# Another order for the start and the end of the first phase of a two-layer convolution and attention kernel on eight cores

## The chip, the cores and the metric

The kernel runs on the 8 NeuronCores of one Trainium2 chip. Each core works on one image of the batch and exchanges nothing with the others. The metric is device time in microseconds, of the slowest core. Names of engines: PE is TensorE, DVE is VectorE, ACT is ScalarE, POOL is GpSimd, SP is SyncE, which only issues transfers here.

## The reference, cut to what matters

```python
# layer 0, x is (8, 128, 128, 128): image, channel, row, column
e = depthwise_conv3x3(x + position_field, conv_w) + conv_b
xf = tokens(e)                                   # (16384, 128) for an image
xf = (xf - mean) * rsqrt(var + 1e-5) * ln_g + ln_b
q, k, v = split(xf @ qkv_w.T)                    # q and k through relu, 8 heads of 16
context = einsum('bhnd,bhne->bhde', k, v)        # a sum over all 16384 tokens
out = einsum('bhnd,bhde->bhne', q, context) / (q . k_sum)
x1 = untokens(out @ proj_w.T + proj_b) + x
# layer 1: channel attention, a depthwise conv of v, an FFT branch (rfft2, weights from gelu), two gates
```

The change touches layer 0 alone, from the convolution to the context.

## The kernel before, in words

An image has 128 rows of 128 pixels. It is worked in 32 steps of 4 rows (512 pixels); two steps make a pair of 8 rows (a piece). The kernel is one block in which each engine's program is written out by hand; engines wait for each other by semaphores. `skewed` sets the order inside a phase: for i = 0, 1, 2, ... every listed stage (lag, f) is called with t = i - lag.

The **first phase** makes the convolution, the normalised tokens, k and q, and sums the context. For a pair of steps ACT makes a seed, one tap of the convolution (`make_seed`, L848; L842 and L844 for the two halves of pair 0). DVE adds seven taps on it: for pair 0 in 14 instructions of 4 rows (`first_taps`, L1106), for the others in 7 of 8 rows (`add_tap`, L1091). PE adds the middle tap, and the position field through a product with stored patches, and centres each pixel over the channels (`center`, L613 to L616). ACT squares and takes the root of the variance (`square_up`, L856, L860), DVE inverts the root (`invert`, L1137) and normalises (`normalize`, L1143). PE turns the tokens (`turn_normed`, L625), ACT scales them (`scale_shift`, L867), PE makes k (`make_k`, L634) and q (`make_q`, L641), ACT takes relu of both (L873, L878), and PE adds k times tokens to the context (`add_context`, L647). DVE's order for an odd step t = 2n+1 is tap 3 of pair n, invert, tap 4, normalize, tap 5, tap 0 of pair n+1, tap 6, and then `take_weights(t)`. ACT's `make_seed` has lag 2 and `square_up` lag 7, so that the seeds of pairs 0, 1 and 2 stand ahead of the first `square_up`. The seed of pair n also waits until the taps of pair n-2 are done, as they share a buffer.

The **setup** comes with it. SP issues, in this order: the taps' weights, the first five rows of x, the next four, `conv_b` and `parity` (both 1 KB or less), `squares` (ten constant matrices, 640 KB), piece 1 of x, thirteen weights of 64 KB, nine small arrays, and then pieces 2 to 15 of x (L491). POOL issues the patches (L1349), four at once and then one for each centred step. DVE builds a small matrix of taps from `parity` and `conv_b` (L1032 to L1034), PE multiplies it (L584), and DVE cuts the result in two parts, the patch weights (L1037 to L1043): all of it ahead of the first tap. The weights arrive untransposed; PE turns them into four banks of PSUM (L588), DVE copies them to SBUF (L1054, L1056) and subtracts (L1058), PE makes three small products from them (`prepare`, L596 to L599), which DVE copies (L1062 to L1067).

At the **end of the first phase** DVE copies the context (L1149, L1150), PE turns it (L654) and multiplies it (L656), and the second phase reads it out with q (`read_out`, L666). The later phases (attention out, FFT branch, the second convolution and the gates) are not touched.

## Time and profile before

| | us |
|---|---|
| median of 3 runs | 847.67 (847.26 to 848.26) |
| the profiled execution's own time | 847.35 |
| its span, from the first to the last instruction, core 7 | 845.8 |
| spans of the eight cores | 843.6 to 845.8 |

The profile is of the slowest core. Times in it are microseconds from the start of the span. A queue has the letter q after its engine, as SPq; PEld is the load of PE's weights, which overlaps products. In brackets behind an instruction stands how long its engine was idle before it, and what ended this.

### The profile page before, as it was taken

The numbers are of one execution on the slowest core, as the hardware profiler recorded it, in microseconds if no ns is written. First come the engines' busy times: TensorE is split into PE (matmuls) and PEld (weight loads), VectorE is DVE, ScalarE is ACT, GpSimd is POOL, SyncE is SP. The second block draws the span as 40 slices with busy tenths as digits, with TensorE's granted clock in tenths as the row PEclk, the third lists the DMA queues.
The fourth block names the chain that finished last, engine by engine and source line by source line (L and its number), as shares of the span: only waits on it lengthen the run. The fifth ranks groups of instructions, "written<-read, shape, count | busy, mean of one in ns | idle before, by whom it ended". The sixth has DMA issues, their size and how long they took to land.

```text
span 845.8 us, 15985 instructions; the slowest of 8 cores (843.6 to 845.8 us)
## 1 busy us (share of the span) xinstructions
PE 732.4 (87%) x4479; PEld 601.4 (71%) x4479; DVE 706.4 (84%) x1003; ACT 448.5 (53%) x1015; POOL 395.8 (47%) x303
## 2 busy tenths in 40 slices
PE   0489999999799999988989899999798888788686
PEld 0478888888689999977888788888455455455353
DVE  2989999993388888878999999996898788788885
ACT  1156667666165566643454534445765556466433
POOL 1000100000032323313556555655299999999998
PEclk9989999999799999997999999999999989999978
DMA  7872112220044444543000000002545555565233
GB/s 174 226 182 51 47 44 50 51 52 1 1 161 165 187 171 168 188 162 101 1 1 2 1 1 1 2 2 76 171 145 165 179 163 174 162 180 169 76 112 125
DMA packets 61701, 86.46 MB, mean 102 GB/s; under 512 B 6568, under 2 KB 24624, under 8 KB 61616
## 3 DMA queue, kind: packets, MB, share of 16 engines
q1 hardware_dynamic: 57008, 77.05, 28.3%
q0 software_dynamic: 4608, 8.39, 4.1%
q8 instruction: 40, 0.66, 0.3%
q14 instruction: 45, 0.37, 0.1%
HBM read 43.47 MB, written 25.17 MB: 81 GB/s over the span
## 4 chain that ended last, share of the span: by engine, by line
PE 46%; DVE 25%; issue 14%; POOL 10%; ACT 3%; DMA 2%; SPq 0%; DVEq 0%; POOLq 0%; ACTq 0%
DVE ring L1014 6%; POOL ring L1398 4%; PE bank L614 4%; DVE ring L1288 4%; DVE ring L1013 4%; PE bank L666 4%; POOL ring L1392 4%; PE bank L647 3%; PE bank L634 3%; PE bank L616 3%; PE bank L641 3%; PE bank L718 3%; PE bank L577 3%; PE bank L578 3%; PE bank L579 3%
## 5 line engine op out<-in xcount | busy, mean ns | idle before, releaser
L1078 DVE SCALAR_TENSOR_TENSOR ring<-plane_a,taps,ring 128x1024 f32<-128x1024 f32 x97 | 175.4, 1810 | 34.9 <-POOL ring L1392 30.4
L1091 DVE SCALAR_TENSOR_TENSOR ring<-plane_a,taps,ring 128x1024 f32<-128x1024 f32 x105 | 132.9, 1278 | 5.8 <-PE bank L616 3.9
L1358 POOL TENSOR_TENSOR ring_r<-ring,ring_r 128x512 fp32r<-128x512 f32 x31 | 39.9, 1287 | 141.9 <-ACT ring_r L893 141.9
L577 PE MATMUL bank<-ring_r,weights_high 128*128 128x512 f32 x160 | 91.1, 569 | 6.4 <-DVE ring L1316 3.9
L1349 POOL DMA_DIRECT2D ring_r<-in_patches x32 | 17.1, 536 | 168.0 <-PE bank L616 167.1
L730 PE MATMUL bank<-squares,ring 128*128 128x128 f32 x512 | 70.2, 284 | 13.6 <-DVE ring L1281 10.2
L1370 POOL TENSOR_TENSOR ring<-ring 128x260 f32<-128x260 f32 x32 | 25.5, 798 | 109.9 <-DVE ring L1288 109.9
L730 PEld LDWEIGHTS bank<-squares,ring 128*128 128x128 f32 x512 | 63.4, 196 | 17.9 <-issue 17.8
L741 PE MATMUL bank<-ring,squares 128*128 128x260 f32 x256 | 67.2, 408 | 8.9 <-DVE ring L1288 8.7
L1398 POOL TENSOR_TENSOR ring<-ring 128x512 f32<-128x512 f32 x31 | 66.8, 2156 | 0.0
L578 PE MATMUL bank<-ring_r,weights_low 128*128 128x512 f32 x160 | 65.6, 410 | 0.0
L579 PE MATMUL bank<-ring_r,weights_high 128*128 128x512 f32 x160 | 65.1, 407 | 0.0
L797 PE MATMUL bank<-squares,ring 128*128 128x128 f32 x256 | 37.7, 294 | 29.6 <-DVE ring_r L1322 29.6
L797 PEld LDWEIGHTS bank<-squares,ring 128*128 128x128 f32 x256 | 34.5, 204 | 40.6 <-issue 39.5
L1385 POOL TENSOR_TENSOR ring<-ring 128x512 f32<-128x512 f32 x31 | 59.7, 1926 | 6.6 <-POOL ring L1382 6.6
L741 PEld LDWEIGHTS bank<-ring,squares 128*128 128x128 f32 x256 | 48.6, 199 | 19.9 <-issue 13.5
L997 ACT ACTIVATE ring<-bank 128x512 f32<-128x512 f32 x32 | 19.1, 597 | 82.2 <-POOL ring L1385 68.4
L614 PE MATMUL bank<-ring,plane_a 128*128 128x128 f32 x256 | 57.4, 307 | 0.0
L1392 POOL TENSOR_TENSOR ring<-ring 128x1024 f32<-128x1024 f32 x15 | 49.0, 3264 | 17.6 <-ACT ring L969 17.6
L1382 POOL TENSOR_TENSOR ring<-ring 128x512 f32<-128x512 f32 x31 | 52.8, 1703 | 2.3
L577 PEld LDWEIGHTS bank<-ring_r,weights_high 128*128 128x128 f32 x160 | 32.4, 202 | 30.2 <-issue 28.3
L1288 DVE TENSOR_TENSOR ring<-ring,bank 128x260 f32<-128x260 f32 x128 | 45.8, 421 | 7.6 <-ACT ring L936 5.2
(162 smaller groups left out, 2032.8 us busy)
## 6 DMA issues: line engine op xcount, KB each, us to landing
ring<-x_scratch SPq DMA_DIRECT2D x64, 256.0 KB, 3.1
ring_r<-in_patches POOLq DMA_DIRECT2D x32, 256.0 KB, 3.0
x_scratch<-ring SPq DMA_DIRECT2D x32, 256.0 KB, 2.0
plane_b<-ring SPq DMA_DIRECT2D x32, 256.0 KB, 2.3
x_low_scratch<-ring_r SPq DMA_DIRECT2D x32, 256.0 KB, 2.5
ring_r<-x_low_scratch SPq DMA_DIRECT2D x32, 256.0 KB, 4.8
ring<-plane_b SPq DMA_DIRECT2D x32, 256.0 KB, 4.5
out<-ring SPq DMA_DIRECT2D x32, 256.0 KB, 3.1
```

The source lines that it names most:

```text
L577: mm(out, left[0], right[1], start=True, stop=False)
L578: mm(out, left[1], right[0], start=False, stop=False)
L579: return mm(out, left[0], right[0], start=False, stop=True)
L614: mm(o, plane_a[:, t * ROWS + k + PE_TAP // 3, PE_TAP % 3:PE_TAP % 3 + W], ring[:, center_tap, 0:128], start=False, stop=False)
L730: last = mm(bank[:, i, k * 128:(k + 1) * 128], flat(slot)[:, k * 128:(k + 1) * 128], square("col_fwd"), start=True, stop=True)
L741: last = mm(bank[:, 2 + i, 0:4 * KW], square(m), ring[:, slot, 0:4 * KW], start=True, stop=True)
L797: last = mm(bank[:, 1, k * 128:(k + 1) * 128], flat(y_in(t))[:, k * 128:(k + 1) * 128], square("col_inv"), start=True, stop=True)
L1078: ins = v.scalar_tensor_tensor(out=eight(slots), in0=tap_rows(t // 2, own[m]), scalar=taps[:, own[m]:own[m] + 1], in1=eight(slots if m els ...
L1091: v.scalar_tensor_tensor(out=eight(parts(n)), in0=tap_rows(n, own[m]), scalar=taps0[:, own[m]:own[m] + 1], in1=eight(parts(n) if m else se ...
L1288: last = v.tensor_tensor(ring[:, prod(t, i), 0:4 * KW], ring[:, spec_x(xs), 0:4 * KW], bank[:, ss, 0:4 * KW], ALU.mult)
L1392: g.tensor_tensor(pair(convs_v(n)), pair(convs_v(n)), pair(tap_v(n)), ALU.add).then_inc(seeded_v, 1)
L1398: g.tensor_tensor(flat(y_out(t)), flat(y_out(t)), flat(base(t)), ALU.add).then_inc(y_done, 1)
```

## The change

It moves work in the setup and at the end of the first phase. DVE makes the seven taps of step 0 (the first half of pair 0) ahead of the patch weights. `conv_b` and `parity` are issued by POOL, ahead of the patches. Of `squares` only the two matrices that are needed first are loaded early; the other eight follow the thirteen weights. PE turns the weights behind `center(1)` in place of ahead of `center(0)`, into banks 3 to 6 in place of 2 to 5, and `prepare` stands behind `center(2)`. ACT copies the turned weights (L894, L895 of the changed kernel), behind its first `square_up`; DVE only subtracts, behind the last tap of pair 1 (`take_weights(3)`), and takes the three small products at `take_weights(4)`. At the end, k of the last two steps is made in one go, and q of steps 30 and 31 is made behind the last part of the context, on PE and on ACT alike.

```diff
--- before.py
+++ after.py
@@ -428,6 +428,7 @@
         small_pe = sem("small_pe")
         small_chain = sem("small_chain")
         weights_chain = sem("weights_chain")
+        weights_set = sem("weights_set")
         gram_chain = sem("gram_chain")
         ksum_done = sem("ksum_done")
 
@@ -480,9 +481,10 @@
                 eng.wait_ge(s, STEPS // len(sems) * 16)
 
         block = ctx.enter_context(nc.Block())
-        n_setup = 2 + (len(VECTORS) - 1) + 2 + len(WEIGHTS)
+        n_setup = 3 + (len(VECTORS) - 1) + 2 + len(WEIGHTS)
 
         nat = plane_b[:, H - len(WEIGHTS):H, :]
+        turned_weights = bank[:, 3:7, :].rearrange("p a (k n) -> p (a k) n", n=128)
 
         @block.sync
         def _(sp):
@@ -499,13 +501,12 @@
 
             sp.dma_start(taps0[:, :], w["conv_w"].rearrange("c o a b -> c (o a b)")).then_inc(taps_in, 16)
             load_rows(slice(0, ROWS + 1), x_first)
+            sp.dma_start(squares[:, 0:2, :], squares_d[:, 0:2, :]).then_inc(squares_in, 16)
             load_rows(slice(ROWS + 1, PIECE + 1), x_in[0])
-            load_vector("conv_b", patch_set)
-            sp.dma_start(parity[:, :], parity_d).then_inc(patch_set, 16)
-            sp.dma_start(squares[:, :, :], squares_d).then_inc(squares_in, 16)
             load_piece(1)
             for i, name in enumerate(WEIGHTS):
                 sp.dma_start(nat[:, i, :], w[name]).then_inc(loads, 16)
+            sp.dma_start(squares[:, 2:, :], squares_d[:, 2:, :]).then_inc(loads, 16)
             sp.dma_start(head_of[:, :], head_of_d).then_inc(loads, 16)
             sp.dma_start(head_cols, head_cols_d).then_inc(loads, 16)
             for name in VECTORS:
@@ -583,16 +584,21 @@
             pe.wait_ge(patch_chain, 2)
             mm(bank[:, 7, 384:512], spread[:, :], square("center"), start=True, stop=True).then_inc(patch_made, 1)
 
-            pe.wait_ge(loads, 16 * n_setup)
-            for i in range(len(WEIGHTS)):
-                last = nc.tensor.transpose(bank[:, 2 + i // 4, (i % 4) * 128:(i % 4 + 1) * 128],
-                                           nat[:, i, :], square("ident"))
-            last.then_inc(pe_ready, 1)
+            def turn_weights(t):
+
+                if t != 1:
+                    return
+                pe.wait_ge(loads, 16 * n_setup)
+                for i in range(len(WEIGHTS)):
+                    last = nc.tensor.transpose(bank[:, 3 + i // 4, (i % 4) * 128:(i % 4 + 1) * 128],
+                                               nat[:, i, :], square("ident"))
+                last.then_inc(pe_ready, 1)
+
             def prepare(t):
 
-                if t:
+                if t != 2:
                     return
-                pe.wait_ge(dve_ready, 3)
+                pe.wait_ge(dve_ready, 2)
                 mm(bank[:, 7, 256:257], head_of[:, :], scale8[:, :], start=True, stop=True)
                 mm(bank[:, 7, 0:128], ctx_x[:, :], weight("v0"), start=True, stop=True)
 
@@ -648,7 +654,10 @@
                               start=t == 0 and k == 0, stop=t == STEPS - 1 and k == 3)
                 last.then_inc(ctx_added, 1)
 
-            skewed([(2, last_two_at_once(turn_normed)), (0, center), (0, prepare), (3, add_context), (2, make_k), (2, make_q)])
+            skewed([(2, last_two_at_once(turn_normed)), (0, center), (0, turn_weights), (0, prepare), (3, add_context), (2, last_two_at_once(make_k)),
+                    (2, before(STEPS - 2, make_q))])
+            make_q(STEPS - 2)
+            make_q(STEPS - 1)
 
             pe.wait_ge(small_dve, 1)
             nc.tensor.transpose(bank[:, 6, 0:128], ctx_x[:, :], square("ident")).then_inc(small_pe, 1)
@@ -877,7 +886,19 @@
                 done(act, q_made, t)
                 op(rows_of(inner_b, t), four(bank[:, 5, :]), ACT.Relu).then_inc(q_done, 1)
 
-            skewed([(9, last_two_at_once(scale_shift)), (7, square_up), (2, make_seed), (9, finish_k), (9, finish_q)])
+            def keep_weights(t):
+
+                if t:
+                    return
+                act.wait_ge(pe_ready, 1)
+                op(weights[:, :, :], turned_weights[:, 0:len(WHOLE) + 1, :], ACT.Copy).then_inc(weights_set, 1)
+                op(weights_high[:, 1:, :], turned_weights[:, len(WHOLE) + 1:len(WEIGHTS), :], ACT.Copy
+                   ).then_inc(weights_set, 1)
+
+            skewed([(9, last_two_at_once(scale_shift)), (7, square_up), (7, keep_weights), (2, make_seed), (9, finish_k),
+                    (9, before(STEPS - 2, finish_q))])
+            finish_q(STEPS - 2)
+            finish_q(STEPS - 1)
 
 
             def copy_out(t):
@@ -1033,37 +1054,34 @@
             v.tensor_scalar(groups[:, :, TAPS:2 * TAPS], weights_of, parity[:, 1:2], None, ALU.mult)
             v.tensor_copy(groups[:, :, 2 * TAPS:2 * TAPS + 1],
                           vector("conv_b").unsqueeze(1).broadcast_to([128, 4, 1])).then_inc(patch_chain, 1)
-            dve.wait_ge(squares_in, 16)
-            v.tensor_scalar(ring[:, center_tap, 0:128], square("center"), taps0[:, PE_TAP:PE_TAP + 1], None, ALU.mult)
-            dve.wait_ge(patch_made, 1)
-            v.tensor_copy(ring_r[:, patch_w, 0:128], bank[:, 7, 384:512]).then_inc(patch_chain, 1)
-            dve.wait_ge(patch_chain, 3)
-            for g in (1, 3):
-                some = slice(g * QUAD, (g + 1) * QUAD)
-                last = v.tensor_tensor(ring_r[some, patch_w, 0:128], bank[some, 7, 384:512],
-                                       ring_r[some, patch_w, 0:128].bitcast(F32), ALU.subtract)
-            last.then_inc(patch_chain, 1)
+            def make_patches():
+
+                dve.wait_ge(squares_in, 16)
+                v.tensor_scalar(ring[:, center_tap, 0:128], square("center"), taps0[:, PE_TAP:PE_TAP + 1], None, ALU.mult)
+                dve.wait_ge(patch_made, 1)
+                v.tensor_copy(ring_r[:, patch_w, 0:128], bank[:, 7, 384:512]).then_inc(patch_chain, 1)
+                dve.wait_ge(patch_chain, 3)
+                for g in (1, 3):
+                    some = slice(g * QUAD, (g + 1) * QUAD)
+                    last = v.tensor_tensor(ring_r[some, patch_w, 0:128], bank[some, 7, 384:512],
+                                           ring_r[some, patch_w, 0:128].bitcast(F32), ALU.subtract)
+                last.then_inc(patch_chain, 1)
 
             def take_weights(t):
 
-                if t == 1:
+                if t == 3:
                     dve.wait_ge(loads, 16 * n_setup)
                     v.tensor_copy(ctx_x[:, :], vector("ln_b").broadcast_to([128, 128]))
-                    dve.wait_ge(pe_ready, 1)
-                    blocks_of = bank[:, 2:6, :].rearrange("p a (k n) -> p (a k) n", n=128)
-                    v.tensor_copy(weights[:, :, :], blocks_of[:, 0:len(WHOLE) + 1, :]).then_inc(dve_ready, 1)
-                    split = blocks_of[:, len(WHOLE) + 1:len(WEIGHTS), :]
-                    v.tensor_copy(weights_high[:, 1:, :], split).then_inc(weights_chain, 1)
-                    dve.wait_ge(weights_chain, 1)
-                    v.tensor_tensor(weights_low[:, 1:, :], split, weights_high[:, 1:, :].bitcast(F32), ALU.subtract
-                                    ).then_inc(dve_ready, 1)
-                if t == 2:
+                    dve.wait_ge(weights_set, 2)
+                    v.tensor_tensor(weights_low[:, 1:, :], turned_weights[:, len(WHOLE) + 1:len(WEIGHTS), :],
+                                    weights_high[:, 1:, :].bitcast(F32), ALU.subtract).then_inc(dve_ready, 1)
+                if t == 4:
                     dve.wait_ge(pe_ready, 2)
                     v.tensor_copy(scale_col[:, :], bank[:, 7, 256:257])
                     v.tensor_copy(shift_v[:, :], bank[:, 7, 0:128])
                     v.tensor_scalar(weight("v0"), weight("v0"), vector("ln_g"), None, ALU.mult)
                     v.tensor_copy(high("gate_fs"), bank[:, 7, 128:256]).then_inc(weights_chain, 1)
-                    dve.wait_ge(weights_chain, 2)
+                    dve.wait_ge(weights_chain, 1)
                     v.tensor_tensor(low("gate_fs"), bank[:, 7, 128:256], high("gate_fs").bitcast(F32), ALU.subtract
                                     ).then_inc(dve_ready, 1)
 
@@ -1110,6 +1128,8 @@
             def taps_before(t):
                 if t < 2:
                     first_taps(t)
+                    if t == 0:
+                        make_patches()
                 elif t % 2:
                     add_tap(t // 2, 3)
                 elif t == 2:
@@ -1343,6 +1363,10 @@
         def _(pool):
             g = nc.gpsimd
 
+            i = VECTORS.index("conv_b")
+            g.dma_start(vectors[:, i:i + 1], w["conv_b"].rearrange("(c o) -> c o", o=1)).then_inc(patch_set, 16)
+            g.dma_start(parity[:, :], parity_d).then_inc(patch_set, 16)
+
             def load_patches(t):
 
                 done(pool, centered, t, 4)
```

How the order of the instructions changes on three engines. First DVE at the start of the program; L1032 and L1053 build the small matrix, L1106 and L1124 are the taps of pair 0, L1091 and L1109 those of the others. Before:

```order
L1034 COPY mix<-vectors 128x4
L1037 TENSOR_SCALAR ring<-squares,taps 128x128 [waits squares_in]
L1039 CAST ring_r<-bank 128x128 [waits patch_made]
L1043 TENSOR_TENSOR ring_r<-bank,ring_r 32x128 [waits patch_chain]
L1043 TENSOR_TENSOR ring_r<-bank,ring_r 32x128
L1106 SCALAR_TENSOR_TENSOR ring<-plane_a,taps,ring 128x512 [waits first_seeded]
L1106 SCALAR_TENSOR_TENSOR ring<-plane_a,taps,ring 128x512 [waits first_chain] x6
L1106 SCALAR_TENSOR_TENSOR ring<-plane_a,taps,ring 128x512 [waits seeded]
L1106 SCALAR_TENSOR_TENSOR ring<-plane_a,taps,ring 128x512 [waits first_chain] x6
L1051 COPY ctx_x<-vectors 128x128 [waits loads]
```

and with the change:

```order
L1055 COPY mix<-vectors 128x4
L1124 SCALAR_TENSOR_TENSOR ring<-plane_a,taps,ring 128x512 [waits first_seeded]
L1124 SCALAR_TENSOR_TENSOR ring<-plane_a,taps,ring 128x512 [waits first_chain] x6
L1060 TENSOR_SCALAR ring<-squares,taps 128x128 [waits squares_in]
L1062 CAST ring_r<-bank 128x128 [waits patch_made]
L1066 TENSOR_TENSOR ring_r<-bank,ring_r 32x128 [waits patch_chain]
L1066 TENSOR_TENSOR ring_r<-bank,ring_r 32x128
L1124 SCALAR_TENSOR_TENSOR ring<-plane_a,taps,ring 128x512 [waits seeded]
L1124 SCALAR_TENSOR_TENSOR ring<-plane_a,taps,ring 128x512 [waits first_chain] x6
L1109 SCALAR_TENSOR_TENSOR ring<-plane_a,taps,ring 128x1024 [waits seeded]
L1109 SCALAR_TENSOR_TENSOR ring<-plane_a,taps,ring 128x1024 [waits dve_chain] x3
L1157 RECIPROCAL rstd<-std 128x4 [waits squared]
```

The seven taps of step 0 (first_chain) now stand ahead of L1060, which needs `squares`; the two big copies are gone from DVE, and four taps of pair 1 stand ahead of its first wait for `squared`.

ACT at the start, with the change (L857 is a seed, L865 and L869 are `square_up`, L876 is `scale_shift`):

```order
L853 ACTIVATE ring<-plane_a,taps 128x512 [waits x_in0]
L857 ACTIVATE ring<-plane_a,taps 128x1024 [waits x_in1]
L857 ACTIVATE ring<-plane_a,taps 128x1024 [waits x_in2,conv0]
L865 ACTIVATE ring,sumsq<-bank 128x128 [waits centered]
L865 ACTIVATE ring,sumsq<-bank 128x128 x3
L869 ACTIVATE std<-sumsq,eps 128x4 [waits ln_chain]
L894 ACTIVATE weights<-bank 128x1152 [waits pe_ready]
L895 ACTIVATE weights_high<-bank 128x512
L865 ACTIVATE ring,sumsq<-bank 128x128 [waits centered]
```

The two copies of the weights (L894, L895) are new here. The seed of pair 2, which waits for `x_in2`, stood ahead of the first `square_up` before, and does now.

PE at the end of the first phase (L634 and L640 make k, L641 and L647 make q; L647 before and L653 now add to the context). Before:

```order
L634 MATMUL bank<-weights,ring 128x128 [waits scaled,k_done]
L634 MATMUL bank<-weights,ring 128x128 x3
L641 MATMUL bank<-ring,weights 128x512 [waits q_done]
L647 MATMUL bank<-ring 128x129 [waits k_done]
L647 MATMUL bank<-ring 128x129 x3
L634 MATMUL bank<-weights,ring 128x128 [waits scaled,k_done]
L634 MATMUL bank<-weights,ring 128x128 x3
L641 MATMUL bank<-ring,weights 128x512 [waits q_done]
L647 MATMUL bank<-ring 128x129 [waits k_done]
L647 MATMUL bank<-ring 128x129 x3
L654 MATMUL bank<-squares,ctx_x 128x128 [waits small_dve]
```

and with the change:

```order
L640 MATMUL bank<-weights,ring 128x128 [waits scaled,k_done]
L640 MATMUL bank<-weights,ring 128x128 x3
L640 MATMUL bank<-weights,ring 128x128 [waits scaled,k_done]
L640 MATMUL bank<-weights,ring 128x128 x3
L653 MATMUL bank<-ring 128x129 [waits k_done]
L653 MATMUL bank<-ring 128x129 x3
L653 MATMUL bank<-ring 128x129 [waits k_done]
L653 MATMUL bank<-ring 128x129 x3
L647 MATMUL bank<-ring,weights 128x512 [waits q_done] x2
L663 MATMUL bank<-squares,ctx_x 128x128 [waits small_dve]
```

Both q products now stand behind the last part of the context and ahead of the turn of the context, and the second waits for ACT's relu of the first (`q_done`), since both use one bank.

## Rows read from the trace of the kernel before

**Rows 1.** Page of the profile: busy time, share of the span and instructions of each engine

```profile
PE 732.4 (87%) x4479; PEld 601.4 (71%) x4479; DVE 706.4 (84%) x1003; ACT 448.5 (53%) x1015; POOL 395.8 (47%) x303
```

**Rows 2.** Stretches: us, busy us of each engine, PEclk, DMA share, GB/s

```profile
12.00:18.00 6.00, 0.77 (x2) 0.50 (x2) 2.11 (x8) 0.77 (x1) 0.00 (x0) 1.00 0.99 279
...
60.00:80.00 20.00, 20.00 (x156) 17.53 (x155) 18.42 (x21) 13.71 (x48) 2.12 (x4) 1.00 0.21 54
...
217.00:229.00 12.00, 7.69 (x33) 6.74 (x34) 4.31 (x12) 0.60 (x1) 0.00 (x0) 0.62 0.00 0
```

**Rows 3.** Timeline of DVE, 13 to 52 us: start, us, engine, line, operation, count [idle before]

```profile
13.12 0.25 DVE L1032 TENSOR_SCALAR mix<-taps,parity 128x36 f32<-128x36 f32 x1 [10.98 <-DMA parity<-in_parity]
...
15.47 0.29 DVE L1037 TENSOR_SCALAR ring<-squares,taps 128x128 f32<-128x128 f32 x1 [1.89 <-DMA squares<-in_squares]
...
17.52 11.68 DVE L1106 SCALAR_TENSOR_TENSOR ring<-plane_a,taps,ring 128x512 f32<-128x512 f32 x14
...
31.41 0.69 DVE L1058 TENSOR_TENSOR weights_low<-bank,weights_high 128x512 fp32r<-128x512 f32 x1
...
32.02 4.06 DVE L1091 SCALAR_TENSOR_TENSOR ring<-plane_a,taps,ring 128x1024 f32<-128x1024 f32 x3
...
35.99 0.15 DVE L1062 COPY scale_col<-bank 128x1 f32<-128x1 f32 x1
...
37.04 1.28 DVE L1091 SCALAR_TENSOR_TENSOR ring<-plane_a,taps,ring 128x1024 f32<-128x1024 f32 x1
...
38.23 0.17 DVE L1137 RECIPROCAL rstd<-std 128x4 f32<-128x4 f32 x1
...
40.23 3.67 DVE L1091 SCALAR_TENSOR_TENSOR ring<-plane_a,taps,ring 128x1024 f32<-128x1024 f32 x3
...
51.13 0.18 DVE L1137 RECIPROCAL rstd<-std 128x4 f32<-128x4 f32 x1 [2.80 <-ACT std L860]
```

**Rows 4.** Timeline of ACT, same stretch and columns

```profile
7.31 0.72 ACT L842 ACTIVATE ring<-plane_a,taps 128x512 f32<-128x512 f32 x1 [4.54 <-DMA plane_a<-in_x]
...
29.30 1.15 ACT L848 ACTIVATE ring<-plane_a,taps 128x1024 f32<-128x1024 f32 x1 [10.91 <-DVE ring L1106]
...
31.89 0.30 ACT L860 ACTIVATE std<-sumsq,eps 128x4 f32<-128x4 f32 x1
```

**Rows 5.** Timeline of PE, 32 to 58 us

```profile
32.25 0.35 PE L596 MATMUL bank<-scale,head_of 8*128 8x1 f32 x2 [1.70 <-DVE weights_low L1058]
...
44.36 0.45 PE L613 MATMUL bank<-ring_r 128*128 128x128 f32 x1 [2.82 <-DVE ring L1091]
...
48.76 1.32 PE L634 MATMUL bank<-weights,ring 128*128 128x128 f32 x8
...
57.17 0.30 PE L613 MATMUL bank<-ring_r 128*128 128x128 f32 x1 [0.47 <-DVE ring L1091]
```

**Rows 6.** Timeline of SyncE's queue and of GpSimd: issues of transfers

```profile
1.55 2.31 POOL L1349 DMA_DIRECT2D ring_r<-in_patches  x4 [0.85 <-POOLq L1413]
...
5.89 4.71 SPq L508 DMA_DIRECT2D plane_b<-in_L_conv_qkv_w  x3
...
15.79 0.43 SPq L508 DMA_DIRECT2D plane_b<-in_L_conv_proj_w  x1
...
21.91 27.57 SPq L491 DMA_DIRECT2D plane_a<-in_x  x14
```

**Rows 7.** DMA issues, of the window 21.9 us (piece 2): count, KB each, us to landing

```profile
plane_a<-in_x SPq DMA_DIRECT2D x1, 512.0 KB, 4.8
```

**Rows 8.** Timeline of PE and ACT at the end of the first phase

```profile
214.43 1.02 PE L641 MATMUL bank<-ring,weights 128*128 128x512 f32 x2
...
215.49 1.13 PE L647 MATMUL bank<-ring 128*128 128x129 f32 x8
...
215.55 0.60 ACT L878 ACTIVATE plane_b<-bank 128x512 f32<-128x512 f32 x1 [0.21 <-PE bank L641]
...
217.22 0.30 PE L654 MATMUL bank<-squares,ctx_x 128*128 128x128 f32 x1 [0.61 <-DVE ctx_x L1150]
```

## The prediction

> **What bounds the kernel now.** I read the page first: PE is busy for 87% of the span and DVE for 84% [rows 1], so both are near a bound on average and the place decides. The stretches by window say where: from 60 to 80 us PE is busy all the time and DVE 92% of it [rows 2]. In this steady part of the first phase nothing that the change touches is on the path; the change leaves the work of a step as it is. What it can shorten is the time until the steady part begins, and the step from the first to the second phase. I take the start of step 4 on PE, at 57.17 us [rows 5], as the mark of the first: it waits 0.47 us for DVE's last tap of pair 2, and behind it the pairs follow each other as before.
>
> The timelines of DVE, ACT and PE show the way to that mark. DVE does nothing until `parity` has landed (13.12 us, 10.98 idle), then waits for `squares` (1.89 us) and for PE's product, and begins the taps at 17.52 [rows 3]. Yet the seed that they need was made by 7.31 + 0.72 = 8.03 us [rows 4]. From there DVE has hardly a gap until 48 us: 14 half taps (11.68 us), the copies of the weights, the taps of pair 1, the small products. So DVE bounds the start, and work taken out ahead of it is worth its full length as long as nothing else is late.
>
> **The start, term by term.** The times are those of the changed kernel, worked out from rows.
>
> 1. *Small loads through POOL's queue.* `parity` landed at 13.1 us because it stood behind rows of x in SP's queue [rows 3]. Now POOL issues it, and `conv_b`, ahead of the patches, from 1.55 us on; an issue takes 2.31 / 4 = 0.58 us there [rows 6]. The landing has two ends: that 13.1 us, in a queue with x ahead, and the end of its issue at 2.7. I take about 6, on the side of the lower end, as nothing is ahead in this queue. The building of the small matrix then hides under the wait for the seed at 8.03. The patches are issued 1.2 us later; they are wanted at 15 us, and that hides it.
> 2. *Seven half taps:* 7 x 11.68 / 14 = 5.84 us [rows 3], from 8.05 to 13.9.
> 3. *Patch weights:* four instructions between 15.47 and 17.52 [rows 3], 2.05 us with the wait for PE's product, which is ready by now. At 0.29 us each and small gaps 1.3 us are left (an estimate), to 15.2. `squares` is only 128 KB in the early part and stands third, so that I count no wait.
> 4. *Seven more half taps,* to 21.05; *four taps of pair 1* at 4.06 / 3 = 1.35 us each [rows 3], to 26.5. DVE is then ready to invert the roots of step 0.
> 5. *What is late next:* the root. ACT makes the seed of pair 2, which waits for piece 2 of x, ahead of `square_up(0)`. SP issues piece 2 at 21.91 us [rows 6] and it lands 4.8 us later [rows 7], at 26.7, the DMA engines being nearly idle just ahead of it. Nobody noticed, as the taps of pair 0 ended at 29.2. When is piece 2 issued now? Three issues of weights took 4.71 us, 1.57 each, where a later one takes 0.43: SP was held back by transfers outstanding [rows 6]. Ahead of the weights now stand 512 KB of `squares` less. At the 279 GB/s of the stretch from 12 to 18 us [rows 2] these are 1.9 us. Two small issues fewer are about 0.9, one more issue of `squares` and what it holds back about 1.0 against (estimates by the 0.43 of a free issue, doubled for the larger ones): 21.9 - 1.8 = 20.1, landing at 24.9. The ends: no holding back at all (13 weights at 0.47 us after 3.7 us, then 5 us for the rest) gives an issue at about 15 us, nothing regained and the added issue gives 22.6.
> 6. *From the seed to the root* ACT needs 31.89 + 0.30 - 29.30 = 2.9 us [rows 4]: root at 27.9, inversion at 28.0. DVE waits 1.5 us. In the kernel before it inverts at 38.23 without a wait.
> 7. From there to the end of pair 1's last tap it is 40.23 + 3.67 - 38.23 = 5.67 us [rows 3], the same instructions: 33.7. PE starts `center(2)` 0.46 us later (44.36 against 43.90): 34.15. That is **10.2 us earlier**.
> 8. *What the moved weights cost.* `take_weights(3)` leaves DVE one broadcast copy and the subtraction: 0.22 + 0.69 = 0.9 us (the first an estimate from the gap at 29.1), to 34.6. ACT's two copies (about 1.7 us, estimated from 0.6 us for 512 columns) lie from 28 to 30 us, where ACT has nothing late. Then DVE does inversion, tap, normalising, tap, 3.1 us, to 37.7, and `take_weights(4)` waits for `prepare`. That stands on PE behind `center(2)`: 48.76 - 44.36 = 4.4 us, as it ran before after an idle time, then three small products of which the first took 0.35 [rows 5], about 1.0 us together: 39.6. **DVE waits 1.9 us here**; queued behind it is tap 3 of pair 2, and PE's step 4 waits for that. The small copies take 37.04 - 35.99 = 1.05 us, the tap 1.35: 42.0. The root of step 2 is there at 34.15 + (51.13 - 44.36) = 40.9, so the old wait of 2.80 us [rows 3] is gone, filled by this. From that inversion to the mark are 57.17 - 51.13 = 6.04 us: 48.1.
>
> The mark moves from 57.17 to 48.1: **9.1 us**. PE itself would be ready at about 46.5 (an estimate), so that it still waits for DVE there, as before.
>
> **The end of the phase.** Before, q31 starts at 214.43 and the last part of the context at 215.49, 1.06 us behind it [rows 8]; q30 took as much. Without these two the last part starts 2.0 us earlier, at 213.5 (a tenth goes to the wait for ACT's relu of k). But both q products stand ahead of the turn of the context, and q31 waits for ACT's relu of q30: 0.9 (context), 215.55 - 214.43 = 1.12 from q's start to its relu, 0.60 for the relu, 0.14 to PE's next start and 0.86 for q31, in all 3.6 us from the start of the last part to the turn, where it was 217.22 - 215.49 = 1.73. That leaves 2.03 - 1.89 = **0.14 us**. The order of work is better, but the one bank for q gives it back.
>
> **Sum.** 9.1 + 0.15 = 9.2 us. The profiled execution took 847.35 us, 0.32 less than the median of the runs: 838.1 on its own scale, up to 838.5 on the median's. I say **838.3**.
>
> **The rivals.**
>
> *A. DVE alone bounds the start.* Piece 2 comes by 23.5 us and `center(2)` runs at the full clock, or the holding back of SP goes altogether. Inversion at 26.6, no wait for `prepare`: mark at about 45, gain 12.2, time 835.2. For it: SP's issues take 0.43 us when free [rows 6]. Against it: POOL's patches share the engines until 12 us as before.
>
> *B. Piece 2 or the weights stay late.* Issue at 22.6, and a landing 1.6 us slower than the 4.8, for the `squares` behind the weights, whose 512 KB take 1.9: 29.0, inversion at 32.1, mark 52.2, gain 5.1, time 842.2. For it: one issue more ahead of piece 2, and x competes with 512 KB that went behind the weights.
>
> *C. The clock holds at the step between the phases.* Mean granted clock from 217 to 229 us is 0.62 [rows 2], that is 1.2 GHz for most of it, after PE idled for results of DVE, at first 0.61 us ahead of the turn of the context [rows 8]. Now q30 and q31 lie in the first of them. If the clock stayed at 2.4 GHz, of 7.7 us of PE's work up to 3.4 would go: 835 to 837.5. The Trainium skill (TensorE: Matmul & The Clock Gate, What's actually happening) says that the throttled state is the default and that activity releases it. By that rule denser work ahead of the read out speaks for C; the gaps of the read out itself, which are unchanged, speak against it.
>
> *D. Slower.* POOL's queue is the mechanism: DVE stands at the small matrix until `parity` lands, with all its taps behind. Each microsecond past 7.5 moves the whole chain; the mark is the landing + 39, so the gain is used up at 18.3 us. At 20 us the kernel takes 849. POOL's issue at 1.55 us stands beside DVE's memsets [rows 6], in 0.58 us each. The Trainium skill (SBUF — State Buffer, SBUF: two separate sides) warns that a transfer issued by GpSimd can be starved of descriptors while DVE runs certain copies. By that rule D would hold if DVE were busy then; but it stands idle, waiting for these very loads, so the starving ends by itself.
>
> That the change doesn't do what it says I leave at nothing: the order of DVE's instructions has the taps ahead of the patch weights.
>
> **How the numbers follow.** Forecast, 836.8 to 840.3: 0.50. A: 0.17. B: 0.20. C, with the forecast's start: 0.10. D: 0.03. The range leaves out most of D, and the far ends of A and B: 835.0 to 842.0. A measurement here can tell 0.2% (1.7 us) from no change. All but D lie below 846; so faster 0.96, within 0.2% 0.02, slower 0.02.
>
> **What would show each step.** DVE's first tap at 8 us; an idle time of 1 to 2 us before its first inversion, ended by the root, and on ACT the seed of pair 2 ended by a landing of x at 25; a second idle time of about 2 us at the copies of the small products, ended by PE; `center(2)` near 34 and step 4 near 48; the pairs behind it as far apart as before; on PE, a gap of 0.85 us between the last two q products. I am wrong if DVE's first tap is later than 10, if the first inversion has no wait (A), or if the shift at step 4 and at the end of the run differ by over 1 us (C, or something later in the run that I don't see).

## The result, and the profile after

The changed kernel takes 843.5 us in the median of six executions, against 847.96 us for the kernel before on the same chip: ratio 0.9941 (0.9925 to 0.9957). By the ratio it is faster by 5.0 us, by the medians by 4.5, where 9.2 were forecast, and 843.5 lies above the range. Two of these six executions and one of the kernel before (862.75, 895.05 and 900.76 us) were in a slower state that any kernel can meet: these medians hold them, ratios and means of cores leave them out. The same kernel compared again on another chip gave 841.73 us, ratio 0.9933 (0.992 to 0.9946), or 5.7 us. The question is where the missing 3.5 to 4.2 us are.

The spans of the cores, and two timelines of the slowest one, core 0 (time 843.58 us, span 842.0). First the view of the cores; in the kernel before they lie between 843.6 and 845.8.

```profile
core 0: 842.0 us, clock 0.948
...
core 4: 839.4 us, clock 0.956
core 5: 836.3 us, clock 0.956
...
core 7: 841.7 us, clock 0.946
```

Timeline of DVE, to be read against [rows 3]; start, busy time, instruction, idle time before it and what ended this:

```profile
8.21 0.25 DVE L1053 TENSOR_SCALAR mix<-taps,parity 128x36 f32<-128x36 f32 x1 [6.06 <-DMA parity<-in_parity]
...
8.58 5.88 DVE L1124 SCALAR_TENSOR_TENSOR ring<-plane_a,taps,ring 128x512 f32<-128x512 f32 x7
14.38 0.28 DVE L1060 TENSOR_SCALAR ring<-squares,taps 128x128 f32<-128x128 f32 x1
...
15.59 5.88 DVE L1124 SCALAR_TENSOR_TENSOR ring<-plane_a,taps,ring 128x512 f32<-128x512 f32 x7
21.39 5.45 DVE L1109 SCALAR_TENSOR_TENSOR ring<-plane_a,taps,ring 128x1024 f32<-128x1024 f32 x4
28.76 0.18 DVE L1157 RECIPROCAL rstd<-std 128x4 f32<-128x4 f32 x1 [1.92 <-ACT std L869]
...
41.30 0.16 DVE L1080 COPY scale_col<-bank 128x1 f32<-128x1 f32 x1 [3.06 <-PE bank L605]
...
47.56 2.48 DVE L1109 SCALAR_TENSOR_TENSOR ring<-plane_a,taps,ring 128x1024 f32<-128x1024 f32 x2 [0.73 <-PE bank L622]
```

The first part is the prediction's, term for term: taps, patch weights in 1.2 us, taps, four taps of pair 1, and a wait of 1.92 us for the root, which ends at 28.76 (forecast 28.0). Behind it stands the wait for `prepare`, 3.06 us in place of 1.9. The timeline of PE, against [rows 5], says what it waited for:

```profile
31.02 1.09 PE L631 MATMUL bank<-squares,ring 128*128 128x128 f32 x4 [5.29 <-DVE ring L1163]
...
34.92 0.45 PE L619 MATMUL bank<-ring_r 128*128 128x128 f32 x1 [2.82 <-DVE ring L1109]
...
39.46 0.58 PE L602 MATMUL bank<-scale,head_of 8*128 8x1 f32 x2
...
40.99 1.91 PE L640 MATMUL bank<-weights,ring 128*128 128x128 f32 x8
42.70 1.91 PE L647 MATMUL bank<-ring,weights 128*128 128x512 f32 x2
44.40 0.82 PE L631 MATMUL bank<-squares,ring 128*128 128x128 f32 x4
44.98 0.31 PE L619 MATMUL bank<-ring_r 128*128 128x128 f32 x1
...
48.18 1.06 PE L640 MATMUL bank<-weights,ring 128*128 128x128 f32 x8
...
50.51 0.30 PE L619 MATMUL bank<-ring_r 128*128 128x128 f32 x1
```

`center(2)` starts at 34.92, near the 34.15 of the forecast. But k of step 0 takes 1.91 us where the same eight products take 1.06 seven microseconds later. The windows give the reason; their columns are those of [rows 2]:

```profile
34.00:46.00 12.00, 11.08 (x49) 9.73 (x50) 8.82 (x17) 5.14 (x14) 0.53 (x1) 0.55 0.94 242
46.00:50.00 4.00, 4.00 (x33) 3.47 (x32) 3.27 (x4) 1.54 (x10) 0.53 (x1) 1.00 0.99 259
```

The granted clock is 0.55 of full from 34 to 46 us, which is 1.2 GHz for nearly all of it, after PE had idled for 5.29 and for 2.82 us. So step 4 starts at 50.51, in place of 48.1.

At the end of the phase the timeline of PE, against [rows 8], shows the order that was forecast, with its gap of 0.84 us between the two q products:

```profile
205.62 2.02 PE L653 MATMUL bank<-ring 128*128 128x129 f32 x16
207.48 1.02 PE L647 MATMUL bank<-ring,weights 128*128 128x512 f32 x2
209.34 1.10 PE L647 MATMUL bank<-ring,weights 128*128 128x512 f32 x2 [0.84 <-ACT plane_b L887]
210.28 0.27 PE L663 MATMUL bank<-squares,ctx_x 128*128 128x128 f32 x1
```

**One core is not enough.** The profile page is of the slowest core, and after this change the cores differ. So I took the same places on all eight (start of an instruction in the trace of each core; mean, and lowest to highest). The third column has 40 cores: five profiled kernels whose programs are the same up to there (for the last four rows the 8 cores of the repeated run).

| us | before | after |
|---|---|---|
| `center(2)` starts | 43.8 (43.0 to 44.4) | 33.4 (31.2 to 35.3) |
| from there to step 4 | 12.8 (12.2 to 12.9) | 14.6 (13.4 to 15.6) |
| step 4 starts | 56.6 (55.9 to 57.2) | 48.0 (45.2 to 50.7) |
| step 4 to step 31 | 146.4 | 146.4 |
| step 31 to the turn of the context | 13.5 | 13.5 |
| turn of the context to the first FFT step | 158.8 (158.2 to 160.0) | 158.7 (157.2 to 160.0) |
| first FFT step to `columns_back(0)` | 220.0 (219.3 to 220.8) | 220.4 (219.9 to 221.1) |
| last phase, from `columns_back(0)` to the end | 249.7 (249.3 to 250.8) | 251.1 (250.3 to 251.7) |

In the timed executions of the repeated comparison the mean core takes 844.8 us before and 837.7 after, 7.1 less; the slowest core is 1.1 us above the mean before and 2.5 after. (In the first comparison the mean core after is at 838.8, the slowest again 2.5 above.) So the forecast of 9.2 lost 0.5 at the start, 0.4 in the FFT phase and 1.4 in the last one (in neither of which anything was changed) and 1.4 in the distance of the slowest core: 5.5, and 5.7 were measured. The experiments ask for the cause of each.

For the two profiled slowest cores, core 7 before and core 0 after, the same sum reads: `center(2)` is 9.4 us earlier (forecast 10.2), step 4 is 6.7 earlier (9.1), the turn of the context 6.9 (9.2), and the end 3.8. So 3.1 us are lost behind the turn, where the work is the same: the read out takes 1.2 more, the FFT phase 0.5 less, the last phase 2.5 more. From the turn to the end the mean core takes 628.5 us before, 630.8 after and 630.2 in the repeated run. Only one execution of the kernel before has a trace, so that how much this stretch varies there from one execution to the next isn't shown.

### The profile page after: what moved, and what is told of

It is laid out like the page before. It is cut to its first block, busy times and chain, and to the rows that moved or that the text cites. A ratio compares the mean times of both kernels' runs of the same rounds, so it can differ in the third digit from the quotient of the medians.

```text
span 842.0 us, 15986 instructions; the slowest of 8 cores (836.3 to 842.0 us)
## 1 busy us (share of the span) xinstructions
PE 736.1 (87%) x4479; PEld 602.5 (72%) x4479; DVE 704.8 (84%) x1001; ACT 451.2 (54%) x1017; POOL 396.8 (47%) x305
## 4 chain that ended last, share of the span: by engine, by line
PE 47%; DVE 22%; issue 14%; POOL 10%; ACT 3%; SPq 2%; DMA 1%; DVEq 0%; POOLq 0%; ACTq 0%
DVE ring L1035 6%; POOL ring L1422 4%; PE bank L620 4%; PE bank L675 4%; DVE ring L1308 4%; DVE ring L1034 4%; POOL ring L1416 4%; PE bank L640 3%; PE bank L653 3%; PE bank L647 3%; PE bank L622 3%; PE bank L727 3%; PE bank L578 3%; PE bank L580 3%; PE bank L579 3%
## 5 line engine op out<-in xcount | busy, mean ns | idle before, releaser
L1096 DVE SCALAR_TENSOR_TENSOR ring<-plane_a,taps,ring 128x1024 f32<-128x1024 f32 x97 | 175.4, 1810 | 35.6 <-POOL ring L1416 30.8
L1109 DVE SCALAR_TENSOR_TENSOR ring<-plane_a,taps,ring 128x1024 f32<-128x1024 f32 x105 | 132.9, 1277 | 7.1 <-PE bank L622 5.0
L739 PE MATMUL bank<-squares,ring 128*128 128x128 f32 x512 | 71.1, 284 | 14.5 <-DVE ring L1301 11.1
L750 PE MATMUL bank<-ring,squares 128*128 128x260 f32 x256 | 64.9, 398 | 9.1 <-DVE ring L1308 8.9
L806 PE MATMUL bank<-squares,ring 128*128 128x128 f32 x256 | 38.5, 298 | 28.9 <-DVE ring_r L1342 28.9
L750 PEld LDWEIGHTS bank<-ring,squares 128*128 128x128 f32 x256 | 47.2, 194 | 20.0 <-issue 13.9
L622 PE MATMUL bank<-squares,ring 128*128 128x128 f32 x256 | 51.5, 284 | 0.0
```

Source lines behind the costliest of these rows:

```text
L622: last = mm(o, flat(part(t))[:, k * 128:(k + 1) * 128], square("center"), start=False, stop=True)
L739: last = mm(bank[:, i, k * 128:(k + 1) * 128], flat(slot)[:, k * 128:(k + 1) * 128], square("col_fwd"), start=True, stop=True)
L750: last = mm(bank[:, 2 + i, 0:4 * KW], square(m), ring[:, slot, 0:4 * KW], start=True, stop=True)
L806: last = mm(bank[:, 1, k * 128:(k + 1) * 128], flat(y_in(t))[:, k * 128:(k + 1) * 128], square("col_inv"), start=True, stop=True)
L1096: ins = v.scalar_tensor_tensor(out=eight(slots), in0=tap_rows(t // 2, own[m]), scalar=taps[:, own[m]:own[m] + 1], in1=eight(slots if m els ...
L1109: v.scalar_tensor_tensor(out=eight(parts(n)), in0=tap_rows(n, own[m]), scalar=taps0[:, own[m]:own[m] + 1], in1=eight(parts(n) if m else se ...
```

## The experiments

All are the changed kernel with the edit shown, unless said otherwise; ratios are to the kernel before, run beside them. **Clock theory**: the losses behind `center(2)`, at the read out and in the last phase are stretches at 1.2 GHz. **Order theory**: they come from who waits for whom. **Landing theory**: the distance between the cores comes from when `conv_b` and `parity` land.

| run | ratio (interval) | mean core | slowest above mean |
|---|---|---|---|
| e1_again | 0.9933 (0.992 to 0.9946) | 837.7 | 2.5 |
| e2_warm | 0.9917 (0.9899 to 0.9934) | 835.5 | 3.3 |
| e3_prep_late | 0.9916 (0.9898 to 0.9934) | 835.4 | 3.4 |
| e4_q_banks | 0.9866 (0.9852 to 0.988) | 832.3 | 2.2 |
| e5_last_warm | 0.9911 (0.9895 to 0.9928) | 836.6 | 2.4 |
| e6_end_old | 0.9931 (0.9919 to 0.9943) | 837.5 | 2.9 |
| e7_seed_early | 0.9922 (0.9907 to 0.9937) | 837.4 | 2.2 |
| e8_take_late | 0.9934 (0.9921 to 0.9946) | 837.8 | 2.8 |
| e9_patches_first | 0.9947 (0.9933 to 0.996) | 838.1 | 3.1 |
| e10_small_on_sp | 0.9968 (0.9956 to 0.998) | 841.5 | 2.1 |
| e11_small_second | 0.9957 (0.9944 to 0.9969) | 839.2 | 3.4 |
| e12_best3 | 0.9878 (0.9861 to 0.9895) | 831.6 | 3.8 |
| e13_held | 0.9908 (0.9891 to 0.9926) | 836.0 | 2.3 |
| e14_held_patches | 0.9918 (0.9902 to 0.9934) | 836.6 | 2.7 |
| e15_best2 | 0.985 (0.9834 to 0.9865) | 830.0 | 2.7 |
| e16_dve_weights | 0.9924 (0.9909 to 0.9939) | 837.1 | 2.7 |
| e17_quiet | 0.9888 (0.9866 to 0.9911) | 834.4 | 2.8 |
| e18_best4 | 0.9875 (0.9843 to 0.9907) | 829.8 | 5.4 |

### The start, behind `center(2)`

**e1_again** is the changed kernel unchanged, to compare the others with.

> The changed kernel as it is, a second time, for its spread over cores and runs. Clock theory (the time of a core hangs on when PE's clock rises behind center(2), and on where it falls later): step 4 starts at 48 to 51 us, 1.5 to 2.5 us later on cores where k(0) runs at the half clock than where it runs at the full one; last phase 250 to 252 us by core. Rival (the loss is fixed by the order of work): all cores lie within 1 us of each other from center(2) to step 4. Time 0.992 to 0.996 of before in both.

**e2_warm** keeps PE busy with products that nobody reads:

```diff
                 last.then_inc(pe_ready, 1)
+                keep_busy(16)       # 16 transposes of ident into bank 7
...
-(0, center)
+(0, busy_until_center), (0, center)      # 20 more ahead of center(2)
```

> 16 idle transposes behind the turn of the weights and 20 ahead of center(2), into a free part of bank 7; nothing else. Clock theory: center(2), prepare, k(0) and q(0) run at the full clock, DVE's wait for prepare goes from 3.1 to under 0.5 us, step 4 starts some 12.5 us behind center(2) in place of 15.6, so at 46 to 47; 2.5 to 3 us faster than the changed kernel, ratio to before 0.989 to 0.992. Order theory (prepare ahead of the copies costs by its place): the time from center(2) to step 4 stays within 0.7 us and the ratio stays at 0.994.

The timeline of PE, core 7:

```profile
29.80 3.90 PE L600 MATMUL bank<-squares 128*128 128x128 f32 x19
33.37 0.40 PE L628 MATMUL bank<-ring_r 128*128 128x128 f32 x1
...
36.73 1.06 PE L649 MATMUL bank<-weights,ring 128*128 128x128 f32 x8
37.62 1.02 PE L656 MATMUL bank<-ring,weights 128*128 128x512 f32 x2
...
45.37 0.30 PE L628 MATMUL bank<-ring_r 128*128 128x128 f32 x1 [0.97 <-DVE ring L1118]
```

k of step 0 takes 1.06 us again, and `center(2)` to step 4 takes 12.0 us on the mean of the cores in place of 14.6, with more work on PE. What ends the wait ahead of step 4 is DVE's tap, as in the kernel before. The window, core 7:

```profile
32.00:44.00 12.00, 12.00 (x89) 10.81 (x88) 11.34 (x19) 6.57 (x23) 1.05 (x2) 0.93 0.91 236
```

In the 12 us behind `center(2)` the granted clock is 0.96 or more on all eight cores, where it was 0.59 to 0.87 on the forty. So PE's clock costs 2.6 us of this stretch, shown by an edit that changes nothing else. In the time of the kernel less of it is left: 0.9917 against 0.9933, 1.4 us, with intervals that overlap, and 2.2 us in the mean core.

**e8_take_late** moves DVE's wait for `prepare` out of the way (`if t == 4` in `take_weights` becomes `if t == 8`), and **e3_prep_late** moves `prepare` itself to step 6 as well.

> The kernel after, with take_weights(4) moved to step 8, so that DVE no longer waits 3.1 us for the small products of prepare between two taps of pair 2. Order theory (step 8 of the prediction: DVE's tap queued behind that wait sets step 4): step 4 comes 2 to 3 us earlier, 46 to 47 on average, ratio 0.990 to 0.991. Clock theory (PE at 1.2 GHz from center(2) to 45 us sets it, and center, prepare, k and q of step 0 must run first): step 4 at most 0.7 us earlier, ratio 0.9925 to 0.9935.

> prepare behind center(6) in place of center(2), and DVE takes its results at step 8 in place of 4. Clock theory: PE's chain from center(2) to center(3) loses the 1.5 us that prepare takes at the half clock and nothing more; step 4 at 49 us, ratio 0.992 to 0.994. Order theory: DVE's whole wait of 3.1 us goes, step 4 starts 3 us earlier, at 47.5, ratio 0.990 to 0.992.

Timeline of DVE in e8_take_late, core 0:

```profile
39.15 0.18 DVE L1157 RECIPROCAL rstd<-std 128x4 f32<-128x4 f32 x1 [1.76 <-ACT std L869]
...
45.06 2.48 DVE L1109 SCALAR_TENSOR_TENSOR ring<-plane_a,taps,ring 128x1024 f32<-128x1024 f32 x2 [2.74 <-PE bank L622]
```

The wait for `prepare` is gone, and on this core DVE waits in two other places in its stead, 1.76 and 2.74 us; on the mean it is 14.3 us to step 4 against 14.6, ratio 0.9934 against 0.9933. The mean hides two kinds of core. By the granted clock in the 12 us behind `center(2)`:

| clock of the core | us to step 4, the forty cores | in e8_take_late |
|---|---|---|
| 0.59 to 0.64 | 14.9 to 15.6 (19 cores) | 15.2 to 15.6 (4 cores) |
| 0.79 to 0.83 | 13.9 to 14.4 (16 cores) | 13.2 to 13.3 (3 cores) |
| 0.84 to 0.87 | 13.4 to 13.8 (5 cores) | 12.8 (1 core) |

So where PE is at 1.2 GHz for most of the stretch, DVE's wait is worth nothing; the slowest core is one of these in four of the five kernels behind the forty, and in e8_take_late. Where the clock comes back earlier, the wait does set step 4 and costs 0.8 to 0.9 us. In e3_prep_late step 4 comes 12.4 us behind `center(2)`, but the steps to 31 then take 147.5 us in place of 146.4, where `prepare` now stands; together 1.1 us are left of it (0.9916). The start of step 4 at 45.7 and the ratio are nearer to what the order theory had expected (47.5, 0.990 to 0.992) than the clock theory (49). As DVE's wait alone is worth at most 0.9 us on a core, most of the 2.2 us to step 4 comes from the work of `prepare` on PE. Neither theory holds alone.

**e16_dve_weights** undoes ScalarE's part: DVE copies the turned weights at the head of `take_weights(3)`.

> The kernel after, with DVE copying the turned weights in step 3 in place of ScalarE (this part of the change undone alone). DVE then does 1.7 to 2.0 us more between center of step 2 and step 4, but waits 1.8 to 3.1 us there for the small products of prepare, which stand on PE behind center 2: the wait shrinks by as much, step 4 moves by less than 0.5 us, ratio 0.9925 to 0.994. Rival, the work on DVE counts in full: 2 us later, ratio 0.9955.

0.9924: no slower, as the 1.7 to 2 us of copies fit into DVE's wait for the small products. Timeline of DVE, core 5:

```profile
33.42 1.35 DVE L1076 COPY weights<-bank 128x1152 f32<-128x1152 f32 x1
34.69 0.68 DVE L1077 CAST weights_high<-bank 128x512 fp32r<-128x512 f32 x1
...
39.70 0.16 DVE L1084 COPY scale_col<-bank 128x1 f32<-128x1 f32 x1 [0.48 <-PE bank L605]
```

So this part of the change carries none of the gain that these runs can tell.

**e9_patches_first** puts `make_patches` ahead of `first_taps` of step 0 again.

> The kernel after, with the patch weights made ahead of the first taps of step 0 again (this part of the change undone alone). Both orders do the same work; what the change's order hides is only DVE's wait for PE's product and for the squares. By the prediction (terms 1 to 3): the first tap comes 1.3 us of work and a wait of 0.3 to 1.0 us later, the end of the taps of pair 0 by that wait alone, so center of step 0 at most 1.0 us later and ratio 0.993 to 0.9945. Rival, the order is what brought the gain: several us later, ratio over 0.996.

First taps at 8.8 to 10.8 us and `center(0)` at 16.1 on the mean, 0.7 later than the 15.4 of the forty cores. But `parity` also landed 0.5 us earlier here. From DVE's first instruction that needs it to `center(0)` it is 8.75 us on every core, where it is 7.6 on every one of the forty: 1.15 us is the wait that the order hides, a little more than the 1.0 that was expected at most. The ratio is 0.9947, 1.2 us above the repeated run, of which 0.4 lie in the mean core; the intervals overlap, so that more than "small" can't be said.

**e7_seed_early** issues piece 2 of x ahead of the thirteen weights (`load_piece(2)` behind `load_piece(1)`).

> The kernel after, with piece 2 of x issued by SP ahead of the thirteen weights in place of behind them and the small loads. Term 5 of the prediction (DVE waits 1.9 us for the root of step 0, since the seed of pair 2 waits for piece 2): the seed starts at 18 to 21 us where it was 26.1, the first inversion at 26.5 to 27 where it was 28.8, and step 4 follows by the same: 1.8 us earlier, ratio 0.991 to 0.992. Rival, the weights then come later and turn_weights holds PE or the stretch at 1.2 GHz just grows: first inversion earlier, but step 4 under 0.7 us earlier, ratio 0.9925 to 0.9935.

DVE no longer waits for the root: `center(2)` stands exactly 17.2 us behind `center(0)` on every core, where it was 17.2 to 21.2. On the mean it is 32.5. Yet step 4 comes at 47.5, 15.0 us behind, as PE has longer at 1.2 GHz: 0.9922, between the two expectations and nearer the rival's.

### The end of the first phase

**e6_end_old** has k and q of the last steps in the order of the kernel before. **e4_q_banks** changes two things at once: it gives the last q product a bank of its own (2), and puts it behind the turn of the context:

```diff
-                done(pe, q_done, t, 1)
-                mm(bank[:, 5, :], weight("q0"), ...)
+                if t < STEPS - 1:
+                    done(pe, q_done, t, 1)
+                mm(bank[:, q_bank(t), :], weight("q0"), ...)   # 2 for the last step, else 5
...
             make_q(STEPS - 2)
-            make_q(STEPS - 1)
             pe.wait_ge(small_dve, 1)
             nc.tensor.transpose(bank[:, 6, 0:128], ctx_x[:, :], square("ident")).then_inc(small_pe, 1)
+            make_q(STEPS - 1)
```

> The kernel after, with the last k and q products of the first phase in the order of the kernel before (each two steps behind, none ahead of the turn of the context). By the prediction the new order is worth 0.14 us, since one bank for q gives the rest back: from center of step 31 to the turn of the context 13.5 to 13.7 us, and ratio 0.9933 to 0.9937 in place of 0.9933. Rival, the new order lets the clock fall earlier and longer at the read out (it is at 1.2 GHz for 11.5 us there where it was 9.8 before): the old order gives 0.5 to 1 us back, ratio 0.992 to 0.9927. Rival, the new order is worth its full 2.0 us: 0.9957.

> The last q product goes to bank 2, does not wait for the relu of the one before, and stands behind the turn of the context. If the one bank for q is what gave back the gain at the end: from center(31) to the turn of the context 11.6 us in place of 13.5, 1.9 us off the whole, ratio 0.990 to 0.992. Rival (the end is bound by the wait for the sum of the context on DVE, not by PE's queue): under 0.5 us.

The old order changes nothing: 13.5 us from step 31 to the turn of the context on every core, as with the new one, and 0.9931. That agrees with the 0.14 us of the prediction, which can't be told from nothing here. e4_q_banks takes 11.5 us there; its PE timeline, core 1, and one window:

```profile
203.74 1.02 PE L650 MATMUL bank<-ring,weights 128*128 128x512 f32 x2
204.60 0.27 PE L664 MATMUL bank<-squares,ctx_x 128*128 128x128 f32 x1
204.71 1.02 PE L650 MATMUL bank<-ring,weights 128*128 128x512 f32 x2
...
206.95 1.16 PE L677 MATMUL bank<-read,plane_b 128*128 128x136 f32 x8 [1.00 <-DVE read L1181]
```

```profile
205.00:223.00 18.00, 12.88 (x84) 10.42 (x83) 11.84 (x34) 6.46 (x12) 2.56 (x2) 1.00 0.08 30
```

The turn follows the first q product at once: the 1.9 us that the last q product took back ahead of the turn are returned. Which of the two edits does it no run tells: with the same bank, but behind the turn, the last q product would not stand in the turn's way either. And the clock stays at 2.4 GHz all through the read out, on all eight cores; from the turn to the FFT it is 156.4 us on the mean, not 158.7. That is rival C's mechanism, and it is worth 2.3 us; the FFT phase is 0.7 us shorter too. So the kernel came out better than expected, 0.9866 where 0.990 to 0.992 had been.

But the gap is not the whole cause of the clock. The granted clock in the 18 us from the turn is 1.00 on 26 of the 32 cores with this edit: all eight here, and 18 of 24 in e12_best3, e15_best2 and e18_best4. Without it, it is 1.00 on 7 of 128. Core 1 of e15_best2, without the gap, and core 5 of e3_prep_late, with it:

```profile
205.00:223.00 18.00, 14.84 (x74) 12.90 (x75) 10.09 (x29) 4.64 (x8) 1.99 (x2) 0.72 0.08 28
...
205.00:223.00 18.00, 11.53 (x70) 8.41 (x70) 9.56 (x31) 4.62 (x8) 1.27 (x1) 1.00 0.04 15
```

They need 159.1 and 156.3 us from the turn to the FFT. The edit makes a fall of the clock rarer, and does not rule it out. What the clock does there differs by core even in one execution. The repeated run e1_again, window view of cores 1 and 4:

```profile
206.00:224.00 18.00, 12.73 (x77) 10.64 (x77) 10.88 (x33) 5.15 (x9) 1.79 (x2) 0.91 0.07 25
...
206.00:224.00 18.00, 13.08 (x51) 10.27 (x50) 7.01 (x18) 2.39 (x4) 0.00 (x0) 0.64 0.00 1
```

Core 1, at 0.91, needs 157.5 us from the turn to the FFT and ends at 834.5; core 4, at 0.64, needs 159.9 and ends at 840.4. Their step 4 had started 3.3 us apart, so that the read out adds 2.4 to the distance between cores and the last phase 1.1; the FFT phase takes 1.0 back. The Trainium skill (TensorE: Matmul & The Clock Gate, What's actually happening) holds the lower clock to be the resting state, which activity lifts. By that rule PE's bursts between DVE's results should bring the clock down, and bursts without the 0.84 us gap less so; the traces of e2_warm and of e4_q_banks agree, with 12.0 and 156.4 us, and core 1 of e15_best2 doesn't, with 159.1.

### The last phase

**e5_last_warm** adds 18 transposes of `ident` into bank 6 behind the first `columns_back`:

```diff
                 last.then_inc(outf_turned, 1)
+                if t == 0:
+                    all_done(pe, back_done)
+                    for _ in range(18):
+                        nc.tensor.transpose(bank[:, 6, 0:128], square("ident"), square("ident"))
```

> The kernel after, with 18 more transposes of `ident` on PE behind the first columns_back, into a bank that nobody uses then: they leave nothing out and fill the 4.55 us in which PE waits for DVE's first taps of the last phase. Clock theory (the last phase is 1.5 us longer than before because PE runs 10.2 us of its beginning at 1.2 GHz on most cores, 3.4 us on some): those stretches go, the phase takes 249.2 to 250.0 us on every core where it took 250.3 to 251.8, ratio to the kernel before 0.9915 to 0.9925 (0.9933 without the edit). Rival, DVE bounds the beginning of the phase whatever PE's clock is: phase and ratio unchanged. Rival, the transposes delay project_s(0): ratio 0.994.

Timeline of PE, core 4, in e1_again:

```profile
594.54 2.05 PE L823 MATMUL bank<-plane_a,mix 128*128 128x512 f32 x2 [4.56 <-DVE ring L1096]
596.38 1.91 PE L824 MATMUL bank<-ring,weights 128*128 128x512 f32 x2
```

and in e5_last_warm, same core:

```profile
590.80 3.61 PE L812 MATMUL bank<-squares 128*128 128x128 f32 x18
595.35 1.10 PE L827 MATMUL bank<-plane_a,mix 128*128 128x512 f32 x2 [0.94 <-DVE ring L1100]
596.29 1.02 PE L828 MATMUL bank<-ring,weights 128*128 128x512 f32 x2
```

The phase takes 250.2 us on the mean (249.9 to 250.5), 0.9 less than without; the ratio, 0.9911, is just below the range that was expected, since the mean core gains 1.1. The runs beside it on the same chip, e6 to e8, take 250.9 to 251.2 us, so that the clock at the beginning of the phase is worth 0.7 to 1.0 us there. That it is the cause of most of the 1.4 us between the two kernels is less sure: on another chip e9, e10 and e11 take 249.7, 250.3 and 250.3 us without this edit (in e9 the FFT phase is 1.0 us longer in turn). The rest I can't place. Why a change at 30 us makes this clock worse 560 us later, where the work is the same, stays open too: in the one trace of the kernel before one core of eight needs over 250.1 us for the phase, in e1_again all of them.

### The distance between the cores

DVE's first instruction that needs `parity` starts at 6.2 to 10.1 us, by core. The view of DMA issues up to 12 us (KB each, median us to landing), core 4 and core 7 of the kernel after:

```profile
vectors<-in_L_conv_conv_b POOLq DMA_DIRECT2D x1, 0.5 KB, 5.6
parity<-in_parity POOLq DMA_DIRECT2D x1, 1.0 KB, 7.6
...
vectors<-in_L_conv_conv_b POOLq DMA_DIRECT2D x1, 0.5 KB, 3.9
parity<-in_parity POOLq DMA_DIRECT2D x1, 1.0 KB, 4.0
```

The prediction took one landing, 6 us, for all. Six runs go after it. **e10_small_on_sp** undoes this part of the change (both behind the first piece of x in SP's queue); **e11_small_second** puts them behind the first five rows of x; **e13_held**, **e14_held_patches** and **e17_quiet** are e7_seed_early with a wait for the landing of the two small loads, as

```diff
+            sp.wait_ge(patch_set, 32)
             load_piece(1)
             load_piece(2)
```

in e13; `pool.wait_ge(patch_set, 32)` ahead of `load_patches` in e14; and in e17 that one, with SP's wait already ahead of `squares`.

> The kernel after, with conv_b and parity behind the first piece of x in SP's queue again (this part of the change undone alone). parity lands at 12 to 13.5 us on every core, where it lands between 6.2 and 10.1 us through POOL's queue by core. Term theory: first tap at 12.5 to 14, some 5 us later, of which 1.9 us are taken by DVE's wait for the root of step 0: center of step 2 is 3 to 3.5 us later on average. Spread theory (of the time that the change does not give, 2.0 us lie in the spread of the cores, which comes from POOL's landing): the cores lie within 1.5 us of each other at center of step 2 again, and the slowest core loses less than the mean, ratio 0.995 to 0.997. Rival, the spread has another source (the clock): the same 2.5 to 4 us between the cores, ratio 0.997 to 0.9985.

> The kernel after, with conv_b and parity issued by SP right behind the first rows of x, ahead of the squares. Spread theory: parity lands at 5 to 6.5 us on all cores, the first tap starts within 1 us of 6.5 on each of them, center of step 2 has a spread under 1.5 us (2.4 to 4 through POOL) and a mean up to 1 us earlier; the slowest core gains 1 to 2 us, ratio 0.990 to 0.992. Rival: the spread of the cores comes from DMA for x and the clock, so it stays, ratio 0.9925 to 0.9935.

> The kernel with piece 2 of x ahead of the weights (the edit of the run before, ratio 0.9922 there), and SP waiting for the landing of conv_b and parity before it issues pieces 1 and 2 of x. If SP's transfers of x spread the landings: first tap at 6.5 to 8 us on every core (6.7 to 9.6 without the wait), center of step 2 at 31 to 32.5 on all of them, cores within 1.5 us there, ratio 0.989 to 0.991. Rival, the landings are spread by something else (patches, or eight cores beginning together): first taps as far apart as before, and the later pieces and weights cost 0 to 1 us, ratio 0.992 to 0.994.

> The same kernel, with POOL waiting for the landing of conv_b and parity before it issues the patches, and no wait on SP. If the patches (256 KB each, 1 MB in all by 12 us) spread the landings: first tap at 6.5 to 8 us on every core and ratio 0.989 to 0.991. Rival: spread as before; the patches of step 0 land 3 to 5 us later, at 15 to 17 us, and make center of step 0 up to 1 us later, ratio 0.992 to 0.994.

> The kernel with piece 2 ahead of the weights; both SP (squares and everything behind them) and POOL (patches) wait for the landing of conv_b and parity, so that only the taps and the first rows of x (320 KB) share the DMA engines with them. If the core's own transfers together spread the landings: first tap at 6 to 7.5 us on every core; the later loads then cost their delay, center of step 0 within 1 us of its place. Rival, the spread lies outside of the core's own later transfers (the first rows of x, POOL's queue itself, or the other cores): first taps still over 2 us apart. Ratio 0.990 to 0.994 either way.

| first tap of DVE, us, lowest to highest of 8 cores | |
|---|---|
| e1_again | 6.7 to 9.4 |
| e10_small_on_sp | 12.6 to 14.8 |
| e11_small_second | 8.6 to 12.5 |
| e7_seed_early | 6.8 to 9.6 |
| e13_held | 6.7 to 9.8 |
| e14_held_patches | 7.0 to 10.2 |
| e17_quiet | 6.1 to 6.9 |

- e10: first taps 5.3 us later than through POOL, `center(2)` 4.4 later on the mean (3 to 3.5 were expected) but the time only 3.0 us more (0.9968 against 0.9933), as the slowest core is 2.1 above the mean. The cores are 2.2 us apart at `center(2)`, between the two theories. It also bears out the prediction's rule that the start of step 4 is the landing + 39 us: 13.0 and 52.2 on the mean. POOL's queue is the part of the change that carries about half of its gain.
- e11 was meant to mend the landings and made them later: two loads of 1 KB or less behind 320 KB of x land at up to 12 us. My expectation was wrong by 3 to 6 us.
- e13 and e14: holding back one of the two streams leaves the distance undiminished: 3.1 and 3.2 us, where it was 2.8.
- e17: with both held back, all eight cores begin their taps within 0.8 us of each other. So a core's own loads behind the first rows of x, those of SP and the patches together, spread the landings, not a latency of POOL's queue. The Trainium skill (DMA: Bandwidth & Descriptors, Queues, rings and completion order) says that a DMA engine takes turns between its queues packet by packet. By that rule a small load in a queue of its own still waits behind packets of the others; the trace agrees, with 4.1 us to landing when quiet (core 1) and 4.0 to 7.6 us when not.

e17 is better than I expected, 0.9888. What is late next shows on core 1, the slowest, in its timelines of DVE and PE:

```profile
36.87 0.69 DVE L1078 TENSOR_TENSOR weights_low<-bank,weights_high 128x512 fp32r<-128x512 f32 x1 [4.64 <-ACT weights_high L897]
```

```profile
32.04 3.01 PE L595 MATMUL bank<-squares,plane_b 128*128 128x128 f32 x13 [9.15 <-DMA taps<-in_L_conv_W_dw]
```

The last of the setup loads lands at 32 us there, and the turn of the weights holds `center(2)` until 35.6, where six of the eight cores start it by 31.4. The distance moved from one landing to another. The start is not bound by PE's clock there: on six of the eight cores the granted clock behind `center(2)` is 0.91 or more, and yet it is 13.6 to 14.4 us to step 4. Timeline of DVE, core 2, where the clock is 1.00:

```profile
32.07 0.69 DVE L1078 TENSOR_TENSOR weights_low<-bank,weights_high 128x512 fp32r<-128x512 f32 x1 [1.51 <-ACT weights_high L897]
33.49 0.18 DVE L1159 RECIPROCAL rstd<-std 128x4 f32<-128x4 f32 x1 [0.73 <-ACT std L871]
```

**The landing theory is shown for the first taps, not for the end.** With the first taps within 0.8 us, the slowest core of e17_quiet still is 2.8 us above the mean, as without. In the profile after, core 4 has the latest first tap (10.5 us) and ends 0.3 us below the mean, and core 7 has the earliest (6.9) and ends second slowest. Core 0, the slowest, is 2.3 us above the mean at the end: 0.2 of it are there at the first tap, 0.5 come up to `center(2)`, 0.6 up to step 4, 0.7 at the read out and 0.4 in the last phase. The late cores are late by several waits and stretches at 1.2 GHz, of which the landing is one.

### Together

**e15_best2** joins e4_q_banks, e7_seed_early, e2_warm and e5_last_warm. **e12_best3** has e11's order on top, **e18_best4** e13's wait.

> The kernel after with five edits together: the last q product in a bank of its own behind the turn of the context, piece 2 of x ahead of the weights, conv_b and parity by SP right behind the first rows of x, 36 transposes that keep PE busy around center of step 2, and 18 at the beginning of the last phase. If the three losses are separate places (clock after center 2: 2 us; one bank for q and the clock at the read out: 4.5 us; last phase: 1 us; landings: 1 to 2 us), they add up: 832 to 834.5 us against 847.7, ratio 0.981 to 0.984. Rival: with the start earlier the clock falls elsewhere and takes a part back, ratio 0.985 to 0.987 (one bank's edit alone is 0.9866).

> The kernel after with four edits: last q product in its own bank behind the turn of the context, piece 2 of x ahead of the weights, 36 transposes around center of step 2, 18 at the beginning of the last phase. If the losses are separate places and only the order of conv_b and parity spoilt the run with five edits (0.9878), they add up here: mean of the cores 829.5 to 831, median 832.5 to 834.5, ratio 0.982 to 0.985. Rival, they don't add up since the clock falls elsewhere: as the edit of the bank alone, 0.9865 to 0.988.

> The four edits (0.985 in their run), with pieces 1 and 2 of x held back until conv_b and parity have landed. Held back pieces gave 0.9908 where 0.9922 was without, intervals overlapping. If that difference is real: 0.983 to 0.985 and the slowest core 2.2 us behind the mean (2.7 there). Rival, it is nothing: 0.985 to 0.987, the mean of the cores at 829.5 to 831.

e15_best2 is the fastest kernel of this study: 835.16 us, 0.985 (0.9834 to 0.9865), its mean core at 830.0 as expected, the median 0.7 us above what was expected. The edit of e4_q_banks alone has 0.9866 (0.9852 to 0.988), an interval that overlaps, so that the other three give little in the time of the slowest core, though 2.3 us in the mean. e12 is slower than e15 by 0.3%, which is about what e11's order costs alone. e18 has the lowest mean, 829.8, and a slowest core 5.4 us above it: in the profiled execution it is core 4, where the turn of the weights waits until 32.91 for the same last load as in e17. Holding back pieces of x brings nothing once the rest is done.

## Why the prediction was wrong, step by step

- **Terms 1 to 4** (landing, taps, patch weights): durations right within 0.1 us. The landing was not 6 but 6.2 to 10.1 us by core. By the prediction's own rule each microsecond past 7.5 moves the chain, so that a mean of 7.8 costs 0.3 us and the latest core 2.6.
- **Term 5** (piece 2): issued at 19.27 us, forecast 20.1; landed 6.8 us later, forecast 4.8; the seed at 26.09, forecast 24.9. Two errors against each other. **Terms 6 and 7**: `center(2)` at 34.92 on the slowest core and 33.4 on the mean, forecast 34.15. Right, by luck in part: on the slowest core 0.8 us late, on the mean 0.8 early.
- **Term 8 failed in its size**: 13.9 us from `center(2)` to step 4, measured 14.6 on the mean and 15.6 on core 0. `prepare` behind `center(2)` was priced by [rows 5] (4.4 us, measured 4.54), but k and q of step 0 and the small products were left at the pace of a PE that has recovered; PE was at 1.2 GHz, and at the full clock the stretch takes 12.0 us (e2). DVE's wait for `prepare`, which sets step 4 in the prediction, does so on the cores where the clock comes back early and not on the slowest ones (e8). The term was 0.7 us too small on the mean and 1.7 on core 0.
- **End of the phase**: 0.14 us forecast, 0.0 measured. e4 gives back 2.0 us where 1.89 had been worked out.
- **The sum failed in what it left out.** It carries the shift at step 4 unchanged to the end, and counts nothing, without a reason, for the phases behind the turn of the context. They took 1.7 us more on the mean (628.5 to 630.2) and 3.1 more on the slowest core. 0.7 to 1.0 us of that is PE's clock at the beginning of the last phase (e5); for the rest, and for why the clock falls there more often than before, the cause stays open. The prediction's own sign for it (shifts at step 4 and at the end that differ by over 1 us) came: on core 0 against core 7 before 6.7 us at step 4 and 3.8 at the end.
- **The sum is that of one core.** It was made of rows of core 7, when the cores ended 2.2 us apart; after the change they end 5.7 us apart, and the slowest is 2.5 us above the mean in place of 1.1. Nothing in the sum stood for these 1.4 us. The landings spread the start, but they are not shown to be what makes the slowest core slow.
- **Rival C** had its place and mechanism right and the change wrong: the clock does not hold with this change (on none of the 16 cores of its two profiles); with e4's edit it held on 26 of 32. **Rival A** and **D** did not happen; of **B** only the later landing of piece 2.
- The range ended at 842.0: it holds the repeated comparison, 841.73, and ends 1.5 us below the first. It took in landings and the clock at the read out, and nothing for the slowest of eight cores.

## What to carry to other kernels

Price a change for the slowest core: read each landing that it puts on the critical path on all cores, and follow the distance between the cores through every phase, the unchanged ones too. Ask at each wait of PE how long the products behind it run at 1.2 GHz: closing a gap of 0.84 us at one place was worth 2.3 us besides its own length in one run, though not on every core of the next. Where a start is bound by small loads, they want the DMA engines for themselves, and then the next load in the row is late.

## What the runs showed of the hardware

- After idle times of 3 to 5 us PE's products ran at 1.2 GHz for 10 us and more although PE was 92% busy in that stretch (granted clock 0.55 from 34 to 46 us). Whether a core falls, and for how long, differs between cores of one execution with the same work.
- In e4_q_banks the clock held at 1.00 through the read out although PE was busy for only 12.9 of 18 us; in e1_again, core 4, it was 0.64 with 13.1 us of busy time. Both entered it at 2.4 GHz. What differs ahead of it is the gap of 0.84 us, but the gap does not decide it: with it core 1 kept 0.91 and core 5 of e3_prep_late 1.00, and without it core 1 of e15_best2 was at 0.72.
- The landing of a 1 KB load took 4.0 to 7.6 us from its issue by core in the same execution, and 4.1 us on a core with its other loads held back.
- In the last phase as a whole the time hardly follows the granted clock: cores 2 and 4 of e1_again, at 0.82 and 0.92 over the phase, took 251.7 and 251.4 us.
